# Half of the routed rows turned by DMA instead of TensorE, and the second gate bank doubled

### What does this kernel compute?

```python
def _L0_ffn_ref(x, gate_w, sgate_w, w13, w2, shared_gate_up_w, shared_down_w):   # x: 2048 x 512
    shared = _silu_and_mul(x @ shared_gate_up_w.T) @ shared_down_w.T
    shared = shared * jax.nn.sigmoid(x @ sgate_w.T)
    topk_w, topk_ids = jax.lax.top_k(softmax(x @ gate_w.T), 4)      # 16 experts
    def body(acc, ew):                     # w13_e: 704 x 512, w2_e: 512 x 352
        w13_e, w2_e, e = ew
        coef = jnp.sum(jnp.where(topk_ids == e, topk_w, 0.0), axis=-1)
        h = _silu_and_mul(x @ w13_e.T)
        return acc + (h @ w2_e.T) * coef[:, None], None
    ...
    return shared + sparse_out
```

### What does the change do?

The high half of `xT` is written by DMA transposes from `xr`, one for each 128 rows, issued by the SyncE queue in the new `turn_high`. TensorE transposes only the low half, into one PSUM bank, and one ScalarE copy takes it out; VectorE's copy is gone. The bank that this frees is a second one for the second column tile. The first step's transposes move ahead of the last shared down product, and a small VectorE job of the router moves by two units.

```diff
-        XB = [b[:].bitcast(F16) for b in bk[0:2]]
-        HB = [[... for b in (bk[2] if u == 0 else bk[7], bk[3], bk[4])] for u in range(2)]
+        XB = bk[0][:].bitcast(F16)
+        HB = [[... for b in ((bk[2], bk[3]) if u == 0 else (bk[7], bk[1])) + (bk[4],)] for u in range(2)]
...
             def load_rows(i, u, k, r):
-                W(sp, s["xT_mm"], 2 * i - 2)
+                if not at(i, 0, 1):
+                    before_, of = later(k, r, -2)
+                    sp.wait_ge(s["xT_mm"], i - 1)
+                    sp.sem_inc(s["spseen"])
+                    sp.wait_ge(hi_in[u], slot_uses(i, u) - 16)
+                    if of < 2:
+                        sp.sem_inc(s["spseen"])
+                        sp.wait_ge(hi2_in[u], 16 * (before_ + 1))
+                    sp.sem_inc(s["spseen"])
                 sp.dma_start(xr[:, u, 0:width(r) // P], step_rows(xs_d, k, r)).then_inc(xs_in[u], 16)
+
+            def turn_high(i, u, k, r):
+
+                sp.wait_ge(xs_in[u], slot_uses(i, u))
+                sp.sem_inc(s["spseen"])
+                W(sp, s["hr_mm"], CT * (i - 1))
+                sp.sem_inc(s["spseen"])
+                sp.dma_start(xT[:, u, 0:KT, 0:P], xr[:, u, 0, 0:D], transpose=True).then_inc(hi_in[u], 16)
+                if r < 2:
+                    sp.dma_start(xT[:, u, 0:KT, P:2 * P], xr[:, u, 1, 0:D], transpose=True).then_inc(hi2_in[u], 16)
...  # SyncE, in step(i), between load_rows(i + 2) and store_rows(i - 2)
+                if not at(i, STEPS - 1):
+                    turn_high(i + 1, 1 - u, *later(k, r, 1))
...  # ScalarE
             def take_rows(i, u, r):
-                act.wait_ge(s["xT_mm"], 2 * i + 1)
-                n = 2 * KT if r < 2 else KT
-                act.activation(xT[:, u, 0:n, 0:P], XB[0][:, 0:n * P].rearrange("p (k s) -> p k s", k=n), ACT.Copy).then_inc(s["xt_a"], 1)
+                act.wait_ge(s["xT_mm"], i + 1)
+                w = width(r)
+                act.activation(xT[:, u, KT:2 * KT, 0:w], XB[:, 0:KT * w].rearrange("p (k s) -> p k s", k=KT), ACT.Copy).then_inc(s["xt_a"], 1)
...  # VectorE
-            def take_rows(i, u, r):
-                dve.wait_ge(s["xT_mm"], 2 * i + 2)
-                n = 2 * KT if r < 2 else KT
-                dst = xT[:, u, :, P:2 * P] if r < 2 else xT[:, u, KT:2 * KT, 0:P]
-                dve.tensor_copy(dst, XB[1][:, 0:n * P].rearrange("p (k s) -> p k s", k=n)).then_inc(s["xt_d"], 1)
...
-                if not at(i, STEPS - 1):
-                    take_rows(i + 1, 1 - u, (r + 1) % 3)
...  # TensorE
+                elif b == 1:
+                    pe.wait_ge(s["silu_ok"], 2 * J - 1)
+                    turn(0, 0, 0)
                 down(b, j, u)
...
-                for t in range(2):
-                    for k in range(2 * KT if r < 2 else KT):
-                        src = xr[:, u, t, tok(k)] if r < 2 else xr[:, u, 0, tok(t * KT + k)]
-                        ins = pe.transpose(XB[t][:, tok(k)], src, id16[:])
-                    ins.then_inc(s["xT_mm"], 1)
+                for k in range(KT):
+                    for t in range(w // P):
+                        at_ = k * w + t * P
+                        ins = pe.transpose(XB[:, at_:at_ + P], xr[:, u, t, tok(KT + k)], id16[:])
+                ins.then_inc(s["xT_mm"], 1)
...
                 pe.wait_ge(s["xt_a"], i + 1)
-                pe.wait_ge(s["xt_d"], i + 1)
+                pe.wait_ge(hi_in[u], slot_uses(i, u))
+                if r < 2:
+                    pe.wait_ge(hi2_in[u], 16 * (group + 1))
                 for ct, m in enumerate(CW):
...
-                    if ct == 0:
+                    if ct < 2:
                         if not at(i, 0, 1):
-                            pe.wait_ge(s["hr_ok"], CT * i - 5)
+                            pe.wait_ge(s["hr_ok"], CT * i - 5 + ct)
```

More of the change, by code:

```diff
@@ L1397, in ffn_block @@
         RB, KB = bk[4], bk[4]
-        XB = [b[:].bitcast(F16) for b in bk[0:2]]
-        HB = [[b[:].rearrange("p (m s) -> p m s", m=2) for b in (bk[2] if u == 0 else bk[7], bk[3], bk[4])] for u in range(2)]
+        XB = bk[0][:].bitcast(F16)
+        HB = [[b[:].rearrange("p (m s) -> p m s", m=2) for b in ((bk[2], bk[3]) if u == 0 else (bk[7], bk[1])) + (bk[4],)] for u in range(2)]
         RYB = bk[5:7]
@@ L1403, in ffn_block @@
             back_in rank_mm rank_ok pos_ok widx_ok racc_ok w13_hi w13_lo w2_hi w2_lo g_mm u_mm silu_ok h_ok h_hi h_lo dn_mm
-            sh_ev xT_mm xt_a xt_d hr_mm hr_silu hr_ok hr_hi hr_lo yr_mm yr_a yr_d dchain pcopy pseen comb fin_t fin_x fin_ok late_mm""".split()
+            sh_ev xT_mm xt_a spseen hr_mm hr_silu hr_ok hr_hi hr_lo yr_mm yr_a yr_d dchain pcopy pseen comb fin_t fin_x fin_ok late_mm""".split()
         s = {n: sem("f_" + n) for n in names}
@@ L1411, in ffn_block @@
         xs_in = [sem(f"f_xs_in{i}") for i in range(2)]
+        hi_in = [sem(f"f_hi_in{i}") for i in range(2)]
+        hi2_in = [sem(f"f_hi2_in{i}") for i in range(2)]
         ys_st = [sem(f"f_ys_st{i}") for i in range(2)]
@@ L1536, in _ @@
             load_rows(1, 1, 0, 1)
+            turn_high(0, 0, 0, 0)
             all_steps(sp, step)
@@ L1984, in beside @@
                     return places
-                return step_experts if at(j, J - 2) else None
+                if at(j, J - 2):
+                    return step_experts
+                return (lambda: weights_of_places(range(2))) if at(j, J - 1) else None
             units(dve, lambda j, u: unit(0, j, u, beside(j)), 1)
-            units(dve, lambda j, u: unit(1, j, u, (lambda: weights_of_places(range(2))) if at(j, J - 2) else None))
-            take_rows(0, 0, 0)
+            units(dve, lambda j, u: unit(1, j, u))
             take_shared(1)
@@ L2078, in turn, with step_gate_up @@
                     pe.wait_ge(s["xt_a"], i)
-                    pe.wait_ge(s["xt_d"], i)
-                for t in range(2):
-                    for k in range(2 * KT if r < 2 else KT):
-                        src = xr[:, u, t, tok(k)] if r < 2 else xr[:, u, 0, tok(t * KT + k)]
-                        ins = pe.transpose(XB[t][:, tok(k)], src, id16[:])
-                    ins.then_inc(s["xT_mm"], 1)
-            def step_gate_up(i, u, r):
+                w = width(r)
+                for k in range(KT):
[3 more added lines that the diff above has]
+                ins.then_inc(s["xT_mm"], 1)
+            def step_gate_up(i, u, group, r):
                 w = width(r)
@@ L2131, in step @@
                 if not at(i, STEPS - 1):
-                    step_gate_up(i + 1, 1 - u, (r + 1) % 3)
+                    step_gate_up(i + 1, 1 - u, *later(k, r, 1))
                 else:
@@ L2145, in _ @@
                 units(pe, lambda j, u, b=b: unit(b, j, u))
-            turn(0, 0, 0)
-            step_gate_up(0, 0, 0)
+            step_gate_up(0, 0, 0, 0)
             all_steps(pe, step)
```

### What did one profiled run look like?

One profiled execution on the slowest core, in us unless ns is written; L12 is line 12 of the kernel. 1 busy time (PEld: TensorE's weight loads), 2 busy tenths in 40 slices (PEclk: granted clock), 3 DMA queues, 4 the chain that ended last, 5 costly groups with the idle time before them and its releaser, 6 DMA issues. The chain is left out here.

```text
span 1864.2 us, 40137 instructions
## 1 busy us (share of the span) xinstructions
PE 1781.7 (96%) x13200; PEld 1088.8 (58%) x13200; DVE 1388.1 (74%) x3018; ACT 1008.2 (54%) x2032; POOL 383.9 (21%) x610
## 2 busy tenths in 40 slices
PE   6988999999999999999899999999999999999998
PEld 3443555555565555646554444878878787774443
DVE  4878887867778777788857445677777777777986
ACT  4544766246671576618844333656665666563332
POOL 0000000000000000001100761232333333324750
PEclk8998999999999999999999999999999999999999
DMA  9941433223331333326628875678788887867983
GB/s 344 398 156 29 103 57 62 52 80 63 65 56 49 83 58 68 76 68 113 114 74 198 295 274 194 241 280 291 277 283 284 285 296 272 288 226 240 313 274 131
DMA packets 277260, 331.35 MB, mean 178 GB/s; under 512 B 194216, under 2 KB 195752, under 8 KB 270000
## 3 DMA queue, kind: packets, MB, share of 16 engines
q1 hardware_dynamic: 253104, 189.66, 36.3%
q0 software_dynamic: 24064, 140.52, 21.0%
HBM read 216.87 MB, written 67.13 MB: 152 GB/s over the span
## 5 line engine op out<-in xcount | busy, mean ns | idle before, releaser
L1844 DVE SCALAR_TENSOR_TENSOR wp<-raw,wp 128x2816 f16<-128x2816 f32 (+1 forms) x90 | 200.7, 2230 | 43.8 <-ACT wp L1648 43.8
L474 POOL TENSOR_SCALAR erec<-erec 128x1 f32<-128x1 f32 x256 | 48.7, 190 | 872.7 <-DVE erec L913 871.4
L637 ACT ACTIVATE probs<-probs,nmx 128x512 f32<-128x512 f32 (+3 forms) x256 | 141.0, 552 | 80.8 <-DVE nmx L929 80.7
L2108 PE MATMUL fb<-tiles,wp 128*128 128x256 f16 (+1 forms) x1728 | 169.6, 255 | 5.6 <-DVE rhf L1920 5.6
L1648 ACT ACTIVATE wp<-raw 128x2816 f16<-128x2816 f32 (+1 forms) x90 | 165.5, 1839 | 3.5 <-DMA raw<-in_w13s 3.5
L2124 PE MATMUL fb<-wp,rhp 128*128 128x512 f16 (+3 forms) x864 | 163.9, 343 | 0.6 <-DVE wp L1849 0.4
L1705 ACT ACTIVATE rhp<-rhf 128x256 f16<-128x256 f32 (+1 forms) x144 | 54.8, 381 | 193.1 <-DVE rhf L1920 190.0
L2108 PEld LDWEIGHTS fb<-tiles,wp 128*128 128x128 f16 x1728 | 144.0, 98 | 23.6 <-DVE rhf L1920 9.1
L1849 DVE SCALAR_TENSOR_TENSOR wp<-raw,wp 128x1536 f16<-128x1536 f32 (+1 forms) x92 | 114.5, 1245 | 49.1 <-ACT wp L1653 49.0
L850 DVE SCALAR_TENSOR_TENSOR small<-rl,iw,small 128x128 f32<-128x128 f32 x240 | 124.6, 545 | 14.9 <-ACT rl L580 14.9
L1031 PE MATMUL pair<-kiT,qiT 128*128 128x128 f16 (+3 forms) x624 | 108.5, 300 | 24.3 <-ACT rl L580 11.2
(11 more groups left out here) (312 smaller groups left out, 3614.0 us busy)
## 6 DMA issues: line engine op xcount, KB each, us to landing
raw<-in_w13s SPq DMA_DIRECT2D x42, 512.0 KB, 5.0
sorted_scratch<-zrow SPq DMA_DIRECT2D x20, 1024.0 KB, 13.4
tiles<-sorted_scratch SPq DMA_DIRECT2D x32, 512.0 KB, 4.2
expert_scratch<-later SPq DMA_DIRECT2D x32, 512.0 KB, 3.4
raw<-in_w2s SPq DMA_DIRECT2D x44, 256.0 KB, 3.2
xt<-in_x SPq DMA_DIRECT2D x20, 256.0 KB, 4.0
oT<-in_wqi SPq DMA_DIRECT2D x4, 1024.0 KB, 7.6
wo<-in_wmod SPq DMA_DIRECT2D x4, 1024.0 KB, 10.7
```

What stands on the lines that cost most here:

```text
L637: act.activation(probs[:, span(t)], probs[:, span(t)], ACT.Exp, scale=-1.0, bias=nmx[:, t:t + 1], accum_out=esum[:, t:t + 1]).then_inc(s[" ...
L1844: dve.scalar_tensor_tensor(out=wp13[:, slot, LO, 0:width], in0=raw13[:, slot, 0:width], scalar=SW, in1=wp13[:, slot, HI, 0:width], op0=ALU ...
L2108: ins = pe.matmul(HB[u][ct][0:m, g, 0:w], wp13[:, u, a, a0:a0 + m], xT[:, u, c * KT + k, 0:w], start=(n == 0), stop=(n == 11))
```

### How fast was the old version?

| what | value |
|---|---|
| median of 3 runs | 1868.62 us (1866.82 to 1871.16) |
| profiled execution | 1865.91 us, span 1864.2 us |
| TensorE matmul busy | 1781.7 us (96%) |
| VectorE busy | 1388.1 us (74%) |
| ScalarE busy | 1008.2 us (54%) |
| GpSimd busy | 383.9 us (21%) |
| DMA engines busy in the slices of the steps | mostly 7 or 8 tenths |
| first and last transpose of routed rows | 1161.2 and 1666.1 us |

### What happened to the run time?

The kernel now needs 1.6% more time.

The change makes the kernel slower: 1935.34 us in the median of six runs (1889.04 to 1954.47), against 1868.88 us before (1864.95 to 1871.16), a ratio of 1.0164 (95% interval 1.0111 to 1.0218). Stalls of the same kind stand further down in the profile of a run of 1899.14 us, with the order of issue turned round, so they are not peculiar to long runs.

The account below looks back on a forecast made before the run. It took the order of work on VectorE and ScalarE to set the routed steps' length, with TensorE nearly full beside it. A 25 us gain, some perhaps lost in handing over, made 1868.6 less 23, 1846 us, range 1835 to 1866.

Parts of the forecast that it names:

- The gain in the steps: Routed steps: VectorE's copy leaves the VectorE and ScalarE chain, about 1.54 us a group of three, 25 us in 16 groups.
- TensorE giving up to 1.9 us: Routed steps: half the transposes go, 1.1 us a group, beside most of a 0.80 us pause, so TensorE gives room.
- So they should be hidden: Routed steps: up to two new DMA transposes a step, issued about 11 us before TensorE needs them, should cost nothing.
- the landing: Routed steps: time for a DMA transpose to land, judged by a larger one of attention that took 3.5 us.
- The way in which it could end slower: Routed steps: small transpose packets fill DMA engines seven to eight tenths busy, weights or high halves land late; chance 0.14.
- Its price for this case: Routed steps, slower case: half a microsecond lost a step would more than eat the gain and give about 1885 us.
- One reading: Routed steps before the change: ScalarE's silu waited for TensorE's gate and up once, 1.3 us, so TensorE is ahead.

### Why was the prediction wrong?

The main cause: a DMA transpose within SBUF and the expert weights streaming in from DRAM hold each other up when both are in flight. TensorE then waits for the transposed half, 13 times and 96.2 us in a profiled run of 1951.58 us, of which 4.8 us have another cause, named below. With plain copies of the same blocks in the same 256-byte pieces at the same places the kernel took 1845.48 us, and with the transposes kept but the weight gathers cut to 256 columns, 1844.88 us. Neither of the two does harm without the other.

- **The gain in the steps: right.** The prediction took VectorE's copy out of a chain of VectorE and ScalarE, 1.54 us in a group of three steps, with TensorE giving up to 1.9 us. In the two runs named, which have no long stall but one in the last step, a group took 31.18 and 31.22 us in the median instead of 32.75 us, 1.57 and 1.53 us less. With thin gathers TensorE still paused behind VectorE, 0.42 us a group where it had been 0.80 us before, so it gave enough; a group without a pause, 2.14 us shorter than before, shows what it can give. That the totals of these runs meet the forecast of 1846 us so closely is in part luck: they hold a wait of 7.1 and 7.3 us in the last step that the forecast did not have, and no run separates what made up for it.
- **"So they should be hidden": the step that failed.** It set 3.5 us, the landing of transposes in attention, where no expert weights stream in, against a lead of about 11 us between issue and need. The lead was right, 10.8 us in the median; the landing was the term that was mis-sized. Beside the weights the second transpose of a step took 7.5 us in the median, which the lead still covers, but 27.1 us at the worst, and of the 40 landings of either transpose on record 11 took over 11 us. With the weights thinned the second transposes landed in 3.4 us, 4.9 us at most. A duration was carried from a quiet stage to a busy one, and its median stood for its tail. In the last step the lead failed as well: the transpose is issued behind a load of shared-expert weights, after TensorE is ready for it, which cost 4.8 us in the changed kernel.
- **The way in which it could end slower: the right side, by another mechanism.** It had the small packets fill DMA engines that were seven to eight tenths busy. Plain copies in as many small pieces lifted the DMA share from 0.79 to 0.88 and the rate from 278 to 306 GB/s, and the kernel got faster. With transposes the share was 1.00 and the rate 259 GB/s: of 40,960 pieces, 1037 took over 90 ns where the median is 18 ns, up to 6038 ns, and one weight row of 11,264 bytes took 11,999 ns where none had taken over 2105 ns before. Its price for this case was also added up wrongly: half a microsecond in each of 48 steps is 24 us, and with 1846 us gives 1870 us, not 1885 us.
- **Issue order is not it, but for the last step.** With each step's transposes issued ahead of the next row load, instead of behind it, the kernel took 1911.82 us, and TensorE still waited 51.4 us. Of the waits of the old order, the one in the last step was gone.
- **The weights suffer as well.** A gather landed in 28.7 us at the worst, against 9.2 us before, and ScalarE waited 29.5 us for weights in the changed kernel. With the transposes added to the kernel before, into a buffer that nobody reads, it took 1894.83 us. There ScalarE waited 11.9 us for weights; TensorE, which needs none of these transposes, waited 55.1 us for rows, whose loads SyncE issues only after the transposes have landed.
- **A long stall costs more than its length.** In one of 10.41 us the granted clock fell from 1.00 to 0.50 (1.2 GHz) while TensorE stood, and the next 24 matmuls took 4.17 us instead of 2.78 us.
- **One reading was off without consequence.** The prediction had ScalarE's silu wait for gate and up once, for 1.3 us; in the same stretch it waited a second time, for 0.9 us. TensorE was ahead all the same.

The Trainium skill's page "DMA: Bandwidth & Descriptors", in "Rules for kernel authors", says that a transpose next to ordinary DMAs needs nothing. It stands there beside a rule on corrupted data; taken as a rule on time it does not fit this case, where 27.1 us at the worst beside the weights stand against 4.9 us beside thin ones. The Trainium skill's page "Advanced Engine Details and Errata", in "X-Bar Transpose (TRN2)", says that "TRN2 transpose DMAs are as fast as regular DMAs". In the median this case agrees (7.5 us, against 8.3 us for plain copies of the same blocks); at the worst, 27.1 us against 11.1 us, it does not.

What stays open is where in the chip a piece is held, and what in a transpose does it: it also moves data between partitions, which the plain copy does not. Whether weights issued from another queue than GpSimd's would do the same was not tried either. Two other causes were: the row loads and stores went on beside the transposes when the gathers were thin, without harm, and it is not the gather's indirection, as with plain loads of as many bytes the kernel took 1884.34 us, 1.0108 times the time before.

### What carries over to other kernels?

Before a transpose goes from TensorE to the DMA engines, look at what else they carry in that stage: a transpose's landing time read from a stage without weight traffic says nothing of its worst case beside it. A plain copy of the same block, at the same place and with the same waits, is a cheap control; here it was fast where the transpose was not, and turning the order of issue round did not mend the transpose. Compare the longest landing with the lead, not the median, look at the traffic that shares the engines as well as at the transfer itself, and check the lead in the last steps too, where other work stands in the queue.

### What was not expected of the hardware?

A DMA share of 1.33 stood beside only 129 GB/s: the share counts time in flight, so a high one can mean held packets as well as much work. And 40,960 small pieces, written as plain copies, did no harm that shows: none took over 58 ns.
